# Adapters' products over 128 rows in place of 48, and two kinds of attention tiles over 92 keys in place of 32 and 62

**Profile.** How to read it: one execution, slowest core, us unless ns; L and a number is a source line. 1 busy time by engine, 2 the same in 40 slices (tenths; PEclk the granted TensorE clock), 3 DMA queues, 4 the chain that set the end, 5 groups by cost and what they waited for, 6 DMA issues and landing times.

```text
span 525.3 us, 10379 instructions; the slowest of 8 cores (519.8 to 525.3 us)
## 1 busy us (share of the span) xinstructions
PE 495.9 (94%) x3500; PEld 445.4 (85%) x3500; DVE 395.7 (75%) x983; ACT 335.5 (64%) x816; POOL 255.4 (49%) x276
## 2 busy tenths in 40 slices
PE   1988989999999999999999999999999999999986
PEld 1777879989989899898889899999999998577764
DVE  4797788477697796897987555888998896766551
ACT  2686777575686886987785446667676672344462
POOL 1208394153194584555643003777778774324340
PEclk9999999999999999999999999999999999999998
DMA  6543100300300702100003213999788730000000
GB/s 194 151 137 101 40 2 2 98 4 0 102 2 1 222 1 62 41 0 1 2 18 94 91 41 111 295 289 279 238 264 253 251 106 5 1 1 1 1 2 17
DMA packets 24599, 46.23 MB, mean 88 GB/s; under 512 B 3666, under 2 KB 17388, under 8 KB 24548
## 3 DMA queue, kind: packets, MB, share of 16 engines
q1 hardware_dynamic: 24548, 45.58, 28.2%
HBM read 45.35 MB, written 0.22 MB: 87 GB/s over the span
## 4 chain that ended last, share of the span: by engine, by line
PE 76%; DVE 11%; ACT 4%; issue 4%; DVEq 2%; POOL 1%; DMA 1%; ACTq 0%; POOLq 0%
PE g_banks L65 8%; PE g_banks L67 7%; PE g_banks L66 7%; PE l_psO L65 5%; PE l_psP L657 4%; PE l_psO L67 4%; PE l_psO L66 4%; PE e_psY L65 3%; PE l_psJ L65 3%; PE l_psJ L66 3%; PE l_psJ L67 3%; PE e_psY L67 2%; PE e_psY L66 2%; PE l_psJ L1454 2%; PE l_psJ L698 2%
## 5 line engine op out<-in xcount | busy, mean ns | idle before, releaser
L2168 POOL TENSOR_TENSOR e_gl<-e_gf,e_gh 128x212 fp32r<-128x212 f32 x56 | 48.4, 866 | 55.7 <-ACT e_gh L1996 55.5
L854 ACT ACTIVATE l_pr<-l_pr,l_nm 120x964 f32<-120x964 f32 (+4 forms) x56 | 56.0, 999 | 20.4 <-DVE l_nm L1040 20.4
L1040 DVE CUSTOM_DVE_ANT_0 l_pr<-g_banks,g_mask 120x964 f32<-120x964 f32 (+3 forms) x48 | 55.2, 1150 | 12.6 <-PE g_banks L67 12.4
L65 PE MATMUL l_psO<-l_pth,l_vh 128*128 128x240 f32 (+1 forms) x192 | 56.6, 295 | 1.0 <-DVE l_ptl L1046 0.8
L862 ACT ACTIVATE l_pth<-l_psP 128x480 fp32r<-128x480 f32 (+2 forms) x78 | 39.7, 543 | 27.6 <-PE l_psP L657 27.5
L66 PE MATMUL g_banks<-e_xtl,e_uhi 128*128 128x212 f32 x200 | 55.4, 277 | 0.0
L67 PE MATMUL g_banks<-e_xth,e_ulo 128*128 128x212 f32 x200 | 55.4, 277 | 0.0
L65 PE MATMUL g_banks<-e_xth,e_uhi 128*128 128x212 f32 x200 | 55.3, 276 | 0.0
L66 PE MATMUL l_psO<-l_ptl,l_vh 128*128 128x240 f32 (+1 forms) x192 | 53.1, 277 | 0.0
L67 PE MATMUL l_psO<-l_pth,l_vl 128*128 128x240 f32 (+1 forms) x192 | 53.1, 276 | 0.0
L65 PE MATMUL l_psJ<-l_wh,l_xh 128*128 128x256 f32 (+2 forms) x140 | 46.2, 330 | 2.3 <-ACT l_m L808 1.1
(11 more groups left out here) (319 smaller groups left out, 1618.8 us busy)
## 6 DMA issues: line engine op xcount, KB each, us to landing
g_w_raw<-in_w_experts SPq DMA_DIRECT2D x28, 768.0 KB, 6.4
c_w_raw<-in_w_experts SPq DMA_DIRECT2D x8, 384.0 KB, 8.0
c_raw<-in_w_qkv_c SPq DMA_DIRECT2D x8, 328.0 KB, 6.7
l_wraw<-in_w_qkv_b SPq DMA_DIRECT2D x4, 512.0 KB, 4.5
l_woraw<-in_w_o_b SPq DMA_DIRECT2D x4, 512.0 KB, 6.4
l_wraw<-in_w_qkv_a SPq DMA_DIRECT2D x4, 512.0 KB, 7.4
l_woraw<-in_w_o_a SPq DMA_DIRECT2D x4, 512.0 KB, 5.3
c_lr<-in_lora SPq DMA_DIRECT2D x12, 112.0 KB, 5.4
```

What stands on the lines that cost most here:

```text
L65: pe.matmul(out, wh, xh, start=start, stop=False)
L854: act.activation(x, x, ACT.Exp, scale=-1.0, bias=nm[0:r, c:c + 1], accum_out=rs[0:r, s:s + 1]).then_inc(probs, 1)
L1040: dve.tensor_tensor_reduce(out=pr[0:r, s % NPR, 0:n], in0=psS[0:r, 0:n], in1=m, scale=-1.0, scalar=BIG, op0=ALU.add, op1=ALU.min, accum_ou ...
L2168: pool.tensor_tensor(gl[:, n % RG, :], gf[:, n % G4, :], gh[:, n % RG, :].bitcast(F32), ALU.subtract).then_inc(g_lo, 1)
```

**Timings so far.**

| what | value |
|---|---|
| median of 3 runs | 525.28 us (525.03 to 525.4) |
| the profiled execution's own time | 527.05 us |
| span of its slowest core | 525.3 us |
| TensorE matmuls busy | 495.9 us (94%), 3500 instructions |
| VectorE busy | 395.7 us (75%) |
| ScalarE busy | 335.5 us (64%) |
| GpSimd busy | 255.4 us (49%) |
| chain that ended last, TensorE's share | 76% |
| chain that ended last, VectorE's share | 11% |
| GpSimd's wait for ScalarE's high parts in the experts (L2168) | 55.5 us over 56 steps |
| mean granted TensorE clock of the slowest core | 0.991 of full speed |

**Reference program.**

```python
# layer 1, attention: 16 heads of 128, values of 16 numbers a head
band = (j <= i) & (j > i - 64)
front_ok = (j < 32) & (j <= i - 64)
mask = where(band | front_ok, 0.0, -inf)
attn = softmax(q @ k.T / sqrt(128) + mask)
out = (attn @ v) @ wo

# layer 1, 8 experts with adapters (LoRA) of rank 16
gup = xf @ gate_up_proj[e] + 2.0 * (xf @ gup_A[e].T) @ gup_B[e].T
gates, h = split(gup, 2)
h = silu(gates) * h
out = h @ down_proj[e] + 2.0 * (h @ down_A[e].T) @ down_B[e].T
y = sum of out over the top 2 experts, weighted by the router
```

**Modification.** The tile of the adapters' split parts, `lh`, gets 128 rows in place of 48. GpSimd clears its four slots in the first four steps of the experts, and ScalarE and VectorE go on writing 48 rows. The adapters' products take all 128 rows, 80 of them zero. In the last attention the front tile (32 keys) and the first early tile (62 keys) are computed over 92 keys; the mask hides the keys that were not computed before.

```diff
+FEWEST = FRONT + 2 * QB
...
     def keys_of(s):
 
-        return FRONT if is_front(s) else P if is_late(s) else FRONT + (tiles[s][1] + 1) * QB
+        return FEWEST if is_front(s) else P if is_late(s) else max(FEWEST, FRONT + (tiles[s][1] + 1) * QB)
...
+    CLEARED_AT = (0, 1, 2, 3)
...
-            sp.dma_start(L["front"][:], a["front1"][:, 0:FRONT]).then_inc(L["masks_in"], 16)
+            sp.dma_start(L["front"][:], a["front1"][:, 0:FEWEST]).then_inc(L["masks_in"], 16)
...
             def adapters_high(e):
...
-                act.activation(L["lh"][:, e % (E // 2), :], L["lr"][:, e % (E // 2), :], ACT.Copy).then_inc(lh_hi, 1)
+                act.wait_ge(lh_clear, min(e, E // 2 - 1) + 1)
+                act.activation(L["lh"][0:LROWS, e % (E // 2), :], L["lr"][:, e % (E // 2), :], ACT.Copy).then_inc(lh_hi, 1)
...
-                x = part_of(L["lh"])
+                x = part_of(L["lh"][0:LROWS])
...
             for n in range(STEPS):
                 pool.wait_ge(g_hi, n + 1)
                 pool.tensor_tensor(gl[:, n % RG, :], gf[:, n % G4, :], gh[:, n % RG, :].bitcast(F32), ALU.subtract).then_inc(g_lo, 1)
+                if n in CLEARED_AT:
+                    pool.memset(L["lh"][:, CLEARED_AT.index(n), :].bitcast(F32), 0.0).then_inc(lh_clear, 1)
...
-    L = {..., "lh": S.sb("lh", [LROWS, E // 2, n], F32R), ...
+    L = {..., "lh": S.sb("lh", [P, E // 2, n], F32R), ...
-         "front": S.sb("front", [FROWS, FRONT], BF16), "late": S.sb("late", [ROWS, HQ, P], BF16)}
+         "front": S.sb("front", [FROWS, FEWEST], BF16), "late": S.sb("late", [ROWS, HQ, P], BF16)}
```

More of the change, by code:

```diff
@@ L1809, in layer0_experts @@
         lr_in, lh_hi, lh_lo = [S.sem(f"lr_in{i}") for i in range(2)], S.sem("lh_hi"), S.sem("lh_lo")
-        fold_mm, folded = S.sem("fold_mm"), S.sem("folded")
+        fold_mm, folded, lh_clear = S.sem("fold_mm"), S.sem("folded"), S.sem("lh_clear")
         gains_out, sum_turned, sum_rows = S.sem("gains_out"), S.sem("sum_turned"), S.sem("sum_rows")
@@ L2181, in layer1_inputs @@
     n = a["lora1"].shape[2]
-    L = {"lr": S.sb("lr", [LROWS, E // 2, n]), "lh": S.sb("lh", [LROWS, E // 2, n], F32R), "W": ExpertWeights(S, a["w_experts1"], 4),
+    L = {"lr": S.sb("lr", [LROWS, E // 2, n]), "lh": S.sb("lh", [P, E // 2, n], F32R), "W": ExpertWeights(S, a["w_experts1"], 4),
          "wo": S.sb("wo", [P, REP, HID]), "early": S.sb("early", [ROWS, HQ, SLOTS[0][1]], BF16),
-         "front": S.sb("front", [FROWS, FRONT], BF16), "late": S.sb("late", [ROWS, HQ, P], BF16)}
+         "front": S.sb("front", [FROWS, FEWEST], BF16), "late": S.sb("late", [ROWS, HQ, P], BF16)}
     L.update({k: S.sem(k) for k in ("masks_in", "wo_in")})
```

**After the run.** Faster: a run takes 0.72% less time than it did.

The changed kernel took 521.48 us (median of 4 runs, 520.74 to 522.15), the kernel before 525.26 us (525.03 to 525.4) on the same chip. The ratio is 0.9928, with a 95% interval of 0.9912 to 0.9944: 3.8 us faster, between 2.9 and 4.6.

A forecast was written before the change was run, and what follows sets the result against it. TensorE was taken to bound both changed stretches, with VectorE giving some of the gain back. From 525.3 us, 4 us for the adapters and 0.7 us for the last attention came off: 520.6 us, between 517.8 and 523.4.

The forecast's parts named there:

- The gap and its cause: Around an adapters' product in layer 0's experts, three TensorE starts take 0.73 us, not 0.36, because of its 48 rows.
- The sum of the gaps: 16 groups of adapters' products between wide ones, 0.37 us each: 5.9 us of TensorE's queue.
- What the other engines take back of it: In the experts, VectorE, busy 19.82 of 20.00 us with the first groups, gives some back; 4 us counted as won.
- The last attention: Eight tiles lose one row change each, 2.4 us at 0.3 us, perhaps half on the path; net 0.7 us.
- The price per tile: In the last attention, each of four fronts and four first tiles loses one row change, 0.3 us.
- the softmax's price: Last attention's wider mask, power and share: 0.1 to 0.2 us a tile on other engines, partly hidden.
- The clears cost nothing: Four GpSimd operations at the start of the experts, where it mostly waits for ScalarE, cost next to nothing.

**Why the prediction was right, and where its parts were wrong.**

I forecast 520.6 us, 4.7 us less than before; measured were 521.48 us, 3.8 us less. **The main cause is the number of rows of a product.** A product over 64 rows or fewer between wider ones stops TensorE's flow on both sides: three starts take 0.73 us in place of 0.36. The change leaves no such product in the adapters nor in the last attention. The adapters' change alone won 2.1 us and the attention's alone 2.3 us.

- **The gap and its cause: right.** I read from TensorE's starts that a product over 48 rows costs 0.73 us where three starts cost 0.36 us, and took the rows for the reason, not a wait. With 128 rows the same starts take 0.36 us. With 64 rows, and everything else as with 128, they take 0.72 us and the kernel 525.41 us, ratio 0.9999 to before; with the adapters over 128 rows and the attention as before it took 523.12 us. In the last attention 92 rows are free of it (272 ns, against 314 ns for 62), and in layer 0 of the kernel before even products over 68 rows start 0.11 to 0.12 us apart. So the price is not proportional to missing rows; it is there in full at 64 and gone at 68. The Trainium skill, TensorEngine Tiling (Array Packing), Available Configurations, lists row tiles of 64 and 32 rows beside the full 128, and its Key Properties say that a change of tiling mode drains TensorE. The gap on entering and on leaving agrees with it; that the array changed its mode is in no record here.
- **The sum of the gaps, 16 x 0.37 = 5.9 us of TensorE's queue: right.** With VectorE relieved (the low parts of the adapters over 8 columns), the kernel took 524.58 us with 48 rows and 519.52 us with 128: 5.1 us. Between the first adapters' product and the last it was 62.9 and 58.4 us. In these 4.5 us, 5.3 us of gaps are gone (from the starts, with 0.115 us taken as the usual distance), and 0.8 us came back, 0.5 us of it as a wait for GpSimd.
- **What the other engines take back of it: mis-sized.** I said that VectorE gives back some 2 us, so that 4 us stay. The adapters' change alone won 2.1 us, so nearly 4 of the 5.9 us went. VectorE's load is what keeps most of them: with it lightened, the gain from the rows rose from 2.1 to 5.1 us, 3.0 us more; by the stretch in the trace it rose from 2.4 to 4.5 us, 2.1 us more. I had looked at one stretch of 20 us, where VectorE was busy 19.82 us, and at VectorE only. With 128 rows TensorE waited 1.4 us for VectorE's additions to the expert weights, and 1.1 us for GpSimd's low parts, on a core whose granted clock was full in both kernels, where before it had waited 0.6 us in all, for VectorE. Of the waits for GpSimd 0.5 us remain with the lighter VectorE, so this part isn't VectorE's.
- **The last attention: undersized.** I counted eight tiles, 0.3 us each, half of it on the path, less the wider softmax: 0.7 us. With this half alone the kernel took 522.67 us against 525.21 us, 2.3 us less (1.4 to 3.1). The price per tile was right: transpose, two value products and the next transpose went from 0.62 to 0.34 us. The last layer itself took 1.0 us less on one and the same core, near half of the gaps' 2.2 us. So the softmax's price was overrated: GpSimd's share went from 361 to 512 ns on a front tile and the power from 322 to 372 ns, mostly beside the path. Another 0.6 us looks like luck, and lies outside the attention: in the adapters' stretch one subtraction of VectorE took 0.73 us in place of 1.20 us, as GpSimd's operation that began within 0.05 us of it took the longer time instead (1.26 us, 0.65 us before), and a wait of TensorE of 0.63 us all but fell away. The last 0.7 us shows in no trace; it is within the interval.
- **The clears cost nothing: right.** They take 0.84 us each on GpSimd, at 324 to 330 us, and the first adapters' product starts at 375.5 us as before (375.6). The kernel with the clears and 64 rows was as fast as before.

Two misses, 2 us too much for the adapters and some 1.6 us too little for the attention, nearly cancelled; that the total came out better than its parts is luck. The halves alone add up to 4.4 us, against 3.8 us for the whole, within its interval (2.9 to 4.6). The 0.6 us of luck is in the attention's half alone: the whole change has a wait of TensorE for VectorE at that place again (0.8 us), as the adapters' half has.

**What to carry to other kernels.**

When TensorE runs without idle time, read the distances between the starts of its matmuls, not the durations: a product whose start and successor come late, with no wait named, is a candidate. Where a product has 64 rows or fewer amid wide ones, filling it with zero rows can be free: here the next start comes 0.12 to 0.13 us behind a product over 128 rows and 256 columns, 80 rows of it zero, as behind its neighbours. 64 rows do not help. Before counting the gain, look at the next engine over the whole stretch: at 90% and more busy it kept a good part here, 3.0 of 5.1 us by the times and 2.1 of 4.5 us by the trace.

**What the runs showed of the hardware.**

VectorE and GpSimd stretch each other's instructions. In the changed kernel, on core 5, one and the same subtraction of VectorE over 128x512 took 1.78 us at 402.01, while GpSimd ran an operation over 128x512 and then one over 128x212, and 0.67 us at 407.32, while GpSimd's was held up. The timelines of that core, GpSimd:

```profile
403.20 1.09 POOL L2171 TENSOR_TENSOR e_gl<-e_gf,e_gh 128x212 fp32r<-128x212 f32 x1
405.24 3.26 POOL L2171 TENSOR_TENSOR e_gl<-e_gf,e_gh 128x212 fp32r<-128x212 f32 x1 [0.95 <-ACT e_gh L1999]
```

and VectorE:

```profile
402.01 1.78 DVE L2039 TENSOR_TENSOR e_ulo<-g_w_raw,e_uhi 128x512 fp32r<-128x512 f32 x1
...
407.32 0.67 DVE L2039 TENSOR_TENSOR e_ulo<-g_w_raw,e_uhi 128x512 fp32r<-128x512 f32 x1
```

GpSimd's subtraction over 128x212 took 3.26 us there, against 1.09 us just before, while VectorE worked without a pause from 405.18 to past 408 us; on the slowest core the chain that ended last runs through it. Which of the two is held up can hang on some hundredths of a us: in the kernel before, a subtraction of VectorE took 1.20 us and GpSimd's beside it 0.65 us; with the attention's tiles alone changed it was 0.73 and 1.26 us, and TensorE was spared most of a wait of 0.63 us. The Trainium skill, SBUF — State Buffer, section "SBUF: two separate sides", says that the two engines share a pair of ports as an exclusive lock: whichever starts first, a VectorE operation with two SBUF inputs or one of GpSimd, holds it for the whole instruction, and the other waits. The durations agree with such a lock; no trace here shows the lock itself. It makes the busy shares of these two engines contain each other's time, and so the room that they seem to have is less than it looks.
